# State-space weights loaded during the return of the routed rows

**Profile.** The page is one execution under the profiler, slowest core; times in us unless marked ns, Lnnn a source line. Parts: engine busy times, 40 slices in busy tenths (PEclk is TensorE's granted clock), DMA queues, the critical chain, the costliest instruction groups (busy, mean ns, idle before and its releaser), DMA issues. The chain is left out here.

```text
span 2308.5 us, 27149 instructions
## 1 busy us (share of the span) xinstructions
PE 1747.0 (76%) x8708; PEld 1370.4 (59%) x8708; DVE 1110.7 (48%) x2611; ACT 658.9 (29%) x1144; POOL 580.0 (25%) x514
## 2 busy tenths in 40 slices
PE   5878877779934799999088888876198886449993
PEld 3646655569931577777067667675165665337772
DVE  1344344454443687887354646553544444361113
ACT  0212211246624433231053543521021112003330
POOL 0016343324410000000020203200066667113330
PEclk9888877869975799999588988975587888559997
DMA  3023000021122100000100000000223232301112
GB/s 70 1 59 104 0 8 8 8 72 55 54 68 72 44 1 1 1 1 0 54 1 1 0 0 0 0 3 2 64 74 93 80 123 86 25 9 35 37 37 82
DMA packets 82507, 82.80 MB, mean 36 GB/s; under 512 B 38273, under 2 KB 62551, under 8 KB 82168
## 3 DMA queue, kind: packets, MB, share of 16 engines
q1 hardware_dynamic: 73724, 65.38, 10.3%
q0 software_dynamic: 6912, 15.34, 2.3%
q10 hardware_dynamic: 1787, 1.02, 0.2%
HBM read 69.97 MB, written 11.75 MB: 35 GB/s over the span
## 5 line engine op out<-in xcount | busy, mean ns | idle before, releaser
L145 POOL TENSOR_TENSOR norm_rstd<-norm_var_eps,minus_half 114x4 f32<-114x4 f32 x34 | 36.5, 1075 | 677.4 <-DVE norm_var_eps L133 677.1
L536 POOL TENSOR_TENSOR kblock<-qkT,c_mask 128x228 f32<-128x228 f32 (+1 forms) x128 | 108.3, 880 | 308.8 <-DVE qkT L2419 214.1
L619 DVE TENSOR_REDUCE negmax<-psum 114x6 f32<-114x684 f32 x96 | 83.5, 869 | 152.2 <-PE psum L560 151.7
L578 PEld LDWEIGHTS psum<-vals,probsT 114*114 114x114 f32 x1152 | 133.3, 192 | 16.6 <-issue 6.9
L578 PE MATMUL psum<-vals,probsT 114*114 114x17 f32 (+1 forms) x1152 | 135.1, 263 | 7.9 <-ACT probsT L610 7.9
L601 ACT ACTIVATE probs<-probs 114x684 f32<-114x684 f32 x96 | 74.0, 771 | 210.0 <-DVE probs L623 210.0
L545 PE MATMUL psum<-c_ident 128*114 128x384 f32 x312 | 122.2, 517 | 2.1 <-DVE h L475 2.1
L2074 DVE TENSOR_TENSOR_SCAN state<-decay,drive 128x456 f32<-128x456 f32 x96 | 105.6, 1100 | 11.2 <-ACT decay L1977 11.1
L560 PE MATMUL psum<-kblock,qkT 128*114 128x228 f32 (+2 forms) x384 | 103.1, 416 | 9.9 <-ACT vals L2350 5.0
L570 PEld LDWEIGHTS psum<-c_ident,probs 114*114 114x114 f32 x576 | 69.0, 151 | 47.6 <-ACT probs L601 32.7
L570 PE MATMUL psum<-c_ident,probs 114*114 114x114 f32 x576 | 82.3, 285 | 17.9 <-ACT probs L601 14.6
(11 more groups left out here) (490 smaller groups left out, 4458.0 us busy)
## 6 DMA issues: line engine op xcount, KB each, us to landing
mix_staged<-i_w_dram SPq DMA_DIRECT2D x32, 288.0 KB, 2.9
plane_raw<-b_w_dram SPq DMA_DIRECT2D x16, 384.0 KB
mix_staged<-i_w_dram SPq DMA_DIRECT2D x16, 384.0 KB, 5.3
back<-rows_out SPq DMA_DIRECT2D x16, 342.0 KB
plane_raw<-b_w_dram SPq DMA_DIRECT2D x8, 576.0 KB
mixed<-i_w_dram SPq DMA_DIRECT2D x16, 288.0 KB
mixed<-i_w_dram SPq DMA_DIRECT2D x8, 384.0 KB
mix_staged<-i_w_dram SPq DMA_DIRECT2D x16, 192.0 KB, 3.1
```

The costliest lines, as they stand in the source:

```text
L536: ins = pool.tensor_tensor(att.kblock[:, b, c, :, :], kT[:, c, cols(b)].unsqueeze(1).to_broadcast(shape), att.mask[:, :].unsqueeze(2).to_b ...
L578: mm = pe.matmul(att.context(u)[:, n, :], att.probsT[:, u % 2, n, :], att.vals[:, u // 2, u % 2 * UNIT_HEADS + n, :], start=True, stop=True)
L619: v.tensor_reduce(att.negmax[:, u % 2, :].rearrange("t (a n) -> t a n", a=2), att.pair(2 * (u % 2)), AX.X, ALU.max, negate=True)
```

**Timings so far.**

| | before |
|---|---|
| time, median of 3 (lowest to highest) | 2307.16 us (2295.2 to 2319.18) |
| the profiled execution | 2310.39 us |
| its span | 2308.5 us |
| mean granted TensorE clock, share of full speed | 0.822 |
| PE busy | 1747.0 us (76%) |
| DVE busy | 1110.7 us (48%) |
| ACT busy | 658.9 us (29%) |
| POOL busy | 580.0 us (25%) |
| HBM read, written | 69.97 MB, 11.75 MB |

**Reference program.**

```python
def _moe(x, Wrouter, W1, W2):               # routed experts, top 2 of 8
    ...
    h = jax.nn.gelu(xf @ W1e, approximate=False)
    acc + we_e[:, None] * (h @ W2e)
...
def _forward(x, Wi, bi, Wconv, bconv, Wdt, bdt, WB, bB, WC, bC, A_log, D, Wo, bo):
    uv = x @ Wi + bi
    u_conv = bconv + sum((u_pad[:, k:k + L, :] * Wconv[:, k] for k in range(K)))
    dt = jax.nn.softplus(u_conv @ Wdt + bdt)
    Bt = (u_conv @ WB + bB).reshape(B, L, dm, ds)      # WB: 192 x 3072
    Ct = (u_conv @ WC + bC).reshape(B, L, dm, ds)      # WC: 192 x 3072
    s = s * jnp.exp(dt_e * A) + dt_e * B_tt * u_t[..., None]
    y = jnp.sum(C_tt * s, axis=-1) + D * u_t
    y = y * jax.nn.sigmoid(v)
    return y @ Wo + bo
```

**Change tried.** The raw pieces of WB and WC get a place of their own each, over expert planes that the last blocks have finished with, and all loads of the state-space stage (small tensors, then the 12 pieces) are issued by SyncE in the routed stage, behind the loads of `back`. In the state-space stage SyncE issues no loads. Half of the stage's working tiles lie over the raw pieces, so all 12 pieces are split before the first tile, and `decay` is cleared after that. ACT splits pieces 0 to 2 between the steps, 4 to 7 ahead of the logarithms, 8 to 11 behind them; DVE follows.

```diff
-def routed_experts_stage(core, a, planes, routing):
+def routed_experts_stage(core, a, planes, routing, state_loads):
...
                         sp.dma_start(back[:, k, at, :], source[:, at, :]).then_inc(returned[g], 16)
+                sp.wait_ge(y_psum, BLOCKS)
+                state_loads.load(sp, a)
...
+STATE_PIECE = 512
+STATE_PIECES = [(kind, p) for part in (range(4), range(4, 6)) for kind in range(2) for p in part]
+STATE_RAW_AT = 229344 - 2 * 2 * D * STATES * 4
...
+class StateLoads:
+
+
+    def __init__(self, core, ctx):
+        _, _, load_sem, _ = stage_tools(core, ctx)
+        self.core, self.at = core, STATE_RAW_AT
+        self.raw = [self.tile(f"state_raw_{kind}", [128, 2, D * STATES], STATE_RAW_AT + kind * 2 * D * STATES * 4)
+                    for kind in range(2)]
+        self.w_in = self.below("w_in", [C, 2, 2, 256])
+        self.w_dt = self.below("w_dt", [128, 2, 256])
+        self.w_out = self.below("w_out", [128, 2, D])
+        self.b_out = self.below("b_out", [T, D])
+        self.per_channel = self.below("per_channel", [128, 2, 9])
+        self.small = load_sem("small_loaded")
+        self.loaded = [load_sem("piece_loaded") for _ in STATE_PIECES]
...
+    def load(self, sp, a):
+
+        def by_rows(main, rest, source):
+            sp.dma_start(main[0:C], source[:, 0]).then_inc(self.small, 16)
+            sp.dma_start(main[C:HIGH], source[0:HIGH - C, 1]).then_inc(self.small, 16)
+            for part in rest:
+                sp.dma_start(part, source[HIGH - C:C, 1]).then_inc(self.small, 16)
+
+        sp.dma_start(self.w_in[:, :, :, 0:D], a["c_wi"].rearrange("d c (m f) -> d c m f", m=2)
+                     ).then_inc(self.small, 16)
+        by_rows(self.per_channel[:, 0, :], [self.per_channel[0:REST, 1, :], self.per_channel[REST:128, 1, :]],
+                a["c_channel"])
+        by_rows(self.w_dt[:, 0, 0:D], [self.w_dt[0:REST, 1, 0:D]], a["c_wdt"])
+        by_rows(self.w_out[:, 0, :], [self.w_out[0:REST, 1, :], self.w_out[REST:128, 1, :]], a["c_wo"])
+        sp.dma_start(self.b_out[:, :], a["c_bo"].to_broadcast([T, D])).then_inc(self.small, 16)
+        for n, (kind, p) in enumerate(STATE_PIECES):
+            at = slice(p * STATE_PIECE, (p + 1) * STATE_PIECE)
+            source, target = a[("c_wb", "c_wc")[kind]], self.raw[kind]
+            sp.dma_start(target[0:C, 0, at], source[:, 0, at]).then_inc(self.loaded[n], 16)
+            sp.dma_start(target[C:HIGH, 0, at], source[0:HIGH - C, 1, at]).then_inc(self.loaded[n], 16)
+            sp.dma_start(target[:, 1, at], source[HIGH - C:C, 1, at].unsqueeze(0).to_broadcast([2, REST, STATE_PIECE])
+                         ).then_inc(self.loaded[n], 16)
+
+
+def ssm_stage(core, a, loads):
...
-        raw = [sb("raw", [128, 2, PIECE]) for _ in range(RAWS)]
+        w_in, w_dt, w_out, b_out, per_channel = loads.w_in, loads.w_dt, loads.w_out, loads.b_out, loads.per_channel
...
+        reused = [STATE_RAW_AT]
+
+        def over_raw(name, shape, dtype=F32):
+
+            size = 4
+            for n in shape[1:]:
+                size *= n
+            reused.append(reused[-1] + size)
+            assert reused[-1] <= 229344
+            return loads.tile(name, shape, reused[-2], dtype)
+
+        y = over_raw("y", [128, 2, N])
+        gate, conv, dt, dtu = ([sb(n, [128, 2, N]), over_raw(n, [128, 2, N])] for n in ("gate", "conv", "dt", "dtu"))
+        x_hi, x_lo, x_rest = ([sb(n, [128, N], F32R), over_raw(n, [128, N], F32R)] for n in ("x_hi", "x_lo", "x_rest"))
+        decay = [over_raw("decay", [128, N]) for _ in range(3)]
+        drive = [over_raw("drive", [128, N]) for _ in range(2)]
+        state = [over_raw("state", [128, N]) for _ in range(2)]
+        product = [over_raw("product", [128, N]) for _ in range(3)]
...
-                for n, (kind, p) in enumerate(PIECES):
-                    if n >= RAWS:
-                        sp.wait_ge(s["low_done"], n - RAWS + 1)
-                    source = a[("c_wb", "c_wc")[kind]][:, :, p * PIECE:(p + 1) * PIECE]
-                    target, loaded = raw[n % RAWS], raw_loaded[n % RAWS]
-                    sp.dma_start(target[0:C, 0, :], source[:, 0, :]).then_inc(loaded, 16)
-                    sp.dma_start(target[C:HIGH, 0, :], source[0:HIGH - C, 1, :]).then_inc(loaded, 16)
-                    sp.dma_start(target[:, 1, :], source[HIGH - C:C, 1, :].unsqueeze(0).to_broadcast([2, REST, PIECE])
-                                 ).then_inc(loaded, 16)
-                    if n == 7:
-                        by_rows(w_out[:, 0, :], [w_out[0:REST, 1, :], w_out[REST:128, 1, :]], a["c_wo"])
-                        sp.dma_start(b_out[:, :], a["c_bo"].to_broadcast([T, D])).then_inc(s["w_loaded"], 16)
...
                 def projected(kind, g):
 
                     i, t = divmod(g, TILES)
-                    pieces = ((4, 8) if t < MAIN else (10, 12))[kind]
-                    if i == 0 and t in (0, MAIN):
-                        pe.wait_ge(s["low_done"], pieces)
+                    if g == 0:
+                        pe.wait_ge(s["low_done"], (4, 8)[kind])
+                    if g == MAIN:
+                        pe.wait_ge(s["low_done"], len(PIECES))
                     if g >= 2:
...
-                    if i == 0 and t == 2:
-                        pe.wait_ge(s["w_loaded"], ALL)
...
                 def high(n):
-                    act.wait_ge(raw_loaded[n % RAWS], 48 * (n // RAWS + 1))
+                    act.wait_ge(loads.loaded[n], 48)
...
                 act.wait_ge(s["rate_ready"], 1)
                 for k in range(STEPS):
                     step(0, k)
-                high(0)
+                    if k % 2:
+                        high(k // 2)
                 conv_high(0)
-                high(1)
+                high(3)
                 for c in range(2):
                     dt_step(0, c)
+                for n in range(4, 8):
+                    high(n)
                 logarithms(0)
-                for n in range(2, HEAD_PIECES):
+                for n in range(8, len(PIECES)):
                     high(n)
+                act.wait_ge(s["decay_cleared"], 1)
                 for g in range(TOTAL):
                     i, t = divmod(g, TILES)
                     decay_tile(g)
-                    if i == 0 and t < len(PIECES) - HEAD_PIECES:
-                        high(HEAD_PIECES + t)
...
                 shifts(0)
-                for part in decay:
-                    v.memset(part[:, :], 0.0)
                 v.memset(u[:, :, :, :], 0.0)
-                v.wait_ge(s["w_loaded"], SMALL)
+                v.wait_ge(loads.small, SMALL)
                 v.tensor_scalar(neg_bv[:, :], per_channel[:, :, 1], -1.0, None, ALU.mult)
                 v.memset(per_channel[REST:128, 1, 4:5], 0.0)
                 v.wait_ge(s["rate_exp"], 1)
                 v.tensor_scalar(rate[:, :], rate[:, :], -1.0, None, ALU.mult).then_inc(s["rate_ready"], 1)
+                low(0)
+                low(1)
                 for k in range(TAPS):
                     conv_step(0, k)
-                low(0)
+                low(2)
                 conv_low(0)
-                low(1)
+                for n in range(3, 8):
+                    low(n)
                 dt_sum(0)
                 dtu_product(0)
-                for n in range(2, HEAD_PIECES):
+                for n in range(8, len(PIECES)):
                     low(n)
+                v.wait_ge(s["low_done"], len(PIECES))
+                for part in decay:
+                    ins = v.memset(part[:, :], 0.0)
+                ins.then_inc(s["decay_cleared"], 1)
                 drive_tile(0)
                 for g in range(TOTAL):
                     i, t = divmod(g, TILES)
@@ -2135,8 +2177,6 @@
                     if g + 1 < TOTAL:
                         drive_tile(g + 1)
                     product_tile(g)
-                    if i == 0 and t < len(PIECES) - HEAD_PIECES:
-                        low(HEAD_PIECES + t)
...
-        def first_routed():
-            with ExitStack() as routing_ctx:
-                planes = ExpertPlanes(core, routing_ctx)
-                routing = Routing(core, routing_ctx)
-                core.numbers = Numbers(core, routing_ctx)
-                first_heads_stage(core, a, planes, routing)
-                routed_experts_stage(core, a, planes, routing)
+        def first_routed_and_states():
+            with ExitStack() as loads_ctx:
+                state_loads = StateLoads(core, loads_ctx)
+                with ExitStack() as routing_ctx:
+                    planes = ExpertPlanes(core, routing_ctx)
+                    routing = Routing(core, routing_ctx)
+                    core.numbers = Numbers(core, routing_ctx)
+                    first_heads_stage(core, a, planes, routing)
+                    routed_experts_stage(core, a, planes, routing, state_loads)
+                ssm_stage(core, a, state_loads)
 
         def rotary_and_second_routed():
```

(58 more changed lines are left out.)

**After the run.** The kernel now needs 1.8% more time.

| | before | after |
|---|---|---|
| time, median of 4 | 2308.13 us | 2351.34 us (2334.34 to 2359.68) |
| ratio, 95% interval | | 1.0179 (1.0136 to 1.0222) |
| the profiled execution, its span | 2310.39, 2308.5 us | 2357.79, 2355.9 us |
| mean granted TensorE clock | 0.822 | 0.814 |
| PE, DVE, ACT, POOL busy | 1747.0, 1110.7, 658.9, 580.0 us | 1749.5, 1109.6, 658.5, 580.5 us |

A forecast was written before the change was run, and what follows sets the result against it. SyncE's DMA queue was taken to bound the kernel where the change acts: +63 us for the late opening, -11 in the head, -11 in the loop, sum +41 or 2348 us; expected 2347 us, range 2318 to 2362.

The forecast's parts named there:

- The opening of the stage: Barrier of L87 ahead of the state-space stage: SyncE, held by its DMA queue, opens it near 751 instead of 688.1, +63 us.
- The head: State-space stage, opening to first scan: loads no longer wait, so 62 us instead of 73.4, -11.
- The loop of the first turn: First turn's scans: the loop no longer carries pieces 8 to 11, 8 scans take 27 us instead of 38.5, -11.
- The sum: Whole kernel: +63 - 11 - 11 = +41 us, or 2348 us; 2347 us expected.
- strongest way to the other side: Barrier ahead of the stage: queue swallows all issues without holding SyncE, opening near 700, 12 - 22 gives 2297 us.
- a faster queue at the 125 GB/s of the back loads: SyncE's loads ahead of the barrier: at that pace the change would leave about +17 us.

**Why the prediction was right.**

The main cause of the 43 us: SyncE, whose DMA queue takes only some pieces ahead, was made to issue all weight loads ahead of a barrier that every engine waits at. Its last issue ended at 749.3 us, while the other engines were done at 686.1, and the state-space stage opened at 752.0 in place of 688.1, 63.9 us later. The stage itself gave back 24 us of them. And most of the delay has a cause of its own: one of the three loads of each piece moved at 49 GB/s, and with that load alone written as two plain loads the delay was 26.7 us and the kernel took 2315.92 us. With the loads issued at the start of the stage instead, and all else of the change kept, the stage opened on time and the kernel took 2316.67 us against 2309.97 before; with the small loads and two pieces early and ten behind the barrier it took 2307.18.

Step by step:

- The opening of the stage. The prediction put it at 751, +63 us, from 6.1 us a piece, twelve pieces, and a queue that holds SyncE until under two pieces are left. It came at 752.0, +63.9. The mechanism held; that the number held within 1 us is in part luck, as two small misses cancel: the pieces went out 6.3 us apart (50.7 us for eight), and their data began to move near 687 us, not 689 (estimate: the last of it landed near 763, where the DMA share falls from 0.13 to 0.08, less twelve pieces).
- The head. The prediction said that the first scan would come 62 us after the opening in place of 73.4, -11. It came after 61.3, -12.1.
- The loop of the first turn. Predicted -11, as the first turn no longer carries four pieces, measured -12.0 (314.4 us from first to last scan, 326.4 before). The prediction did not ask how much of it was work, waiting for loads or clock. In the kernel before, with the slow load altered and nothing else, the loop took 319.9 us, so 6.5 of the 12 went with the slow load. The rest is the work on the four pieces and the clock, which the runs do not separate: the full clock came 10 us behind the first scan, before 30.
- Not in the sum: from the last scan to the next stage it is now 13.6 us, before 12.2, +1.4. About 1.0 of it is clock: the second half of the last projection took 2.90 us at a granted 0.50, before 1.56 at 1.00, the first half 2.54 against 2.91. The other 0.4 lie between DVE's last work and the next stage, where the change adds one more set of semaphores to clear, with a barrier of its own; that this is the cause was not tested. The second half, in the kernel before and in the kernel after:

```profile
1097.00 1.56 PE L1889 MATMUL psum<-w_out,y 128*114 128x192 f32 x8 [0.65 <-DVE h L2110]
...
1136.43 2.90 PE L1926 MATMUL psum<-w_out,y 128*114 128x192 f32 x8 [0.65 <-DVE h L2147]
```

- The sum. Predicted +41 (2348 us by the sum, 2347 as the forecast), found +41.1 in this part of the trace; 2351.34 us measured. The 2 us between 41.1 and the measured 43.2 are less than the interval of the ratio (31 to 51 us), so nothing is to be explained there.
- The forecast's strongest way to the other side was that the queue takes all issues without holding SyncE, with the opening near 700 and 2297 us. It did not happen: from the fourth piece on the first issue of each stood 5.0 to 5.7 us. Loading the doubled 64 rows in two plain halves then made a queue in which no issue of a piece stood. The opening still came 26.7 us later than before and the kernel took 2315.92 us: issuing itself is 2.25 us a piece with four issues in each. With the three issues of the forecast it would be 1.5 us a piece, as the first two pieces show, and the opening near 706 (estimate: 685.2, where the first piece was issued, twelve times 1.5, and 2.7 to the opening). So that branch was priced some 6 us too low.
- What the prediction took as given and did not ask: why a piece of 512 KB takes 6 us. It spoke of a faster queue at the 125 GB/s of the back loads, for about +17 us; by its own terms (4.2 us a piece) that comes to about +22. The pace is not the queue's but that of one form of load. Half of each piece, 256 KB, came by a load whose source has an outermost, repeated dimension of 2, and it ran at a DMA share of 0.13, that of two engines of 16, at 49 GB/s: 5.3 us of the 6.3 (estimate, 262 thousand bytes at 49 GB/s). With the same bytes in two plain loads of 64 rows, all loads of the pieces together moved at 238 GB/s with a share of 0.83. That agrees with the Trainium skill, "DMA: Bandwidth & Descriptors", section "Rules for kernel authors": an outermost dimension smaller than 16, for instance a leading broadcast of c copies, keeps the whole DMA on at most c engines. So the late opening was of the change's making, but most of its size came from a line that the change only moved: with that line altered, the kernel after took 2315.92 us, +0.4% in place of +1.8%.

And the aim of the change, weights that are there when the stage wants them, was worth 24 us, 12 up to the first scan and 12 in the loop, against the 64 us by which the stage opened late. The kernel before with only that one load altered took 2291.13 us against 2307.43, 16 us less: the wait that the change meant to hide was mostly the slow load, and is better removed than moved. With that load altered the first scan came 60.2 us after the opening without any early load, no later than the 61.3 us of the kernel after.

**What to carry to other kernels.**

Loads issued early are free only if the engine that issues them gets through before the next barrier: its queue took about two pieces ahead here, 1 MB in rows of 2 KB (whether it counts rows or bytes stays open), and from then on the engine stood for the time of the transfer. Put ahead of the barrier what the queue swallows, and the rest behind it. And before a transfer is hidden, divide its bytes by its time and look at the DMA share of that stretch: 86 GB/s at a share of 0.26, with 0.13 in most of it, says that the form of a load is at fault, not the memory.

**What the runs showed of the hardware.**

- A load of 128 rows of 2 KB whose source pattern begins with a repeated dimension of 2 moved at 49 GB/s with a DMA share of 0.13. With rows of 8 KB such loads moved at 53 GB/s and 0.13. With the same bytes as two loads of 64 rows, the stream of loads of 96, 32 and 64 rows moved at 238 GB/s and 0.83 over 24 us.
- SyncE's queue holds SyncE while such a load is at work: 5.0 to 5.7 us for each piece from the fourth on, and 22.1 us where that load was 1 MB. With plain loads it stood for no piece.
- A second hardware queue (ScalarE's) does not run beside the first for free: with six pieces in it, issuing the back loads took 48.4 us in place of 16.9 (one execution).
- TensorE's clock differed between stretches of the same work: the last matmul group of the stage took 1.56 us at a granted 1.00 and 2.90 us at 0.50. In the first turn PE reached a granted 1.00 10 us behind the first scan where no piece was awaited, and 30 us behind it where pieces were.
- With POOL idle for 57.9 to 95.0 us ahead of the opening, the head of the stage took the same 61.2 to 61.3 us in four kernels: the length of the pause made no difference to it.
